# Six layers written out, each with one attention section, and FP4 rounding from exponent bits

### Which function is being tuned?

```python
def fp4_quant_dequant(x):                       # third round's feed-forward, blocks of 16
    xb = x.reshape(shape[:-1] + (shape[-1] // 16, 16))
    scale = jnp.maximum(jnp.max(jnp.abs(xb), axis=-1, keepdims=True) / 6.0, 1e-12)
    xn = xb / scale
    idx = jnp.searchsorted([0.25, 0.75, 1.25, 1.75, 2.5, 3.5, 5.0], jnp.abs(xn))
    return ([0, .5, 1, 1.5, 2, 3, 4, 6][idx] * jnp.sign(xn) * scale).reshape(shape)
...
def attn_layer(x, Wqkv, qs, ksc, Wo):           # last stage
    q, k, v = split_heads(x @ Wqkv)             # 16 heads of 64
    q, k = l2norm(q) * qs, l2norm(k) * ksc
    q = q * cos * scale + rotate_half(q) * sin * scale
    k = k * cos / scale + rotate_half(k) * sin / scale
    return merge_heads(local_attention(q, k, v)) @ Wo    # window 32, softmax over 64 keys
for i in range(6):
    x = attn_layer(shift_tokens(x), Wqkv[i], q_scale[i], k_scale[i], Wo[i]) + x
    x = ffn_layer(shift_tokens(x), ln_g[i], ln_b[i], W1[i], b1[i], W2[i], b2[i]) + x
```

### What does the change do?

It does four things. `quantize` no longer compares with seven midpoints: it divides the signed value by its block's scale, masks out the exponent bits as an integer, clamps at 1.0, multiplies by 1.5 x 2^22, and adds and subtracts that number, which rounds to the grid with the sign kept; 9 operations instead of 14, and no sign from ScalarE. The six iterations are written out as Python code, so every semaphore target and address is a constant. `project`, `local_attention` and the output product become one section, `attend`, that shares eight PSUM banks: the pipeline's first turns and sines may start before the last projection step is done, and the output product is taken batch by batch behind the last groups. An exponential on one column is issued on ScalarE ahead of the first group.

```diff
-                    STEPS = 14
-                    step, side = signal("fp4_step", STEPS), signal("fp4_sign", 2)
+                    STEPS = 9
+                    step, side = signal("fp4_step", STEPS), signal("fp4_magnitude", 1)
                     with nc.Block() as block:
                         @block.scalar
                         def _(act):
                             nc.scalar.activation(mag[:, 0:width], v, ACT.Abs).then_inc(side.sem, 1)
-                            nc.scalar.activation(sgn[:, 0:width], v, ACT.Sign).then_inc(side.sem, 1)
 
                         @block.vector
                         def _(dve):
@@ -1709,19 +1711,14 @@
                             then(nc.vector.tensor_reduce(amax[:, 0:nb], blocks(mag), AX.X, ALU.max))
                             then(nc.vector.tensor_scalar(amax[:, 0:nb], amax[:, 0:nb], 1.0 / 6.0, 1e-12, ALU.mult, ALU.max))
                             then(nc.vector.reciprocal(inv[:, 0:nb], amax[:, 0:nb]))
-                            then(nc.vector.tensor_tensor(blocks(mag), blocks(mag), of_block(inv), ALU.mult))
-
-                            dve.wait_ge(side.sem, side.at(0, 2))
-
-                            then(nc.vector.tensor_scalar(v, m, 5.0, 2.0, ALU.is_gt, ALU.mult))
-                            then(nc.vector.scalar_tensor_tensor(v, m, 3.5, v, ALU.is_gt, ALU.add))
-                            then(nc.vector.scalar_tensor_tensor(v, m, 2.5, v, ALU.is_gt, ALU.add))
-                            then(nc.vector.tensor_scalar(v, v, 2.0, None, ALU.mult))
-                            for mid in (1.75, 1.25, 0.75, 0.25):
-                                then(nc.vector.scalar_tensor_tensor(v, m, mid, v, ALU.is_gt, ALU.add))
-
-                            then(nc.vector.scalar_tensor_tensor(v, v, 0.5, sgn[:, 0:width], ALU.mult, ALU.mult))
                             v3 = v.rearrange("p (n k) -> p n k", k=FP4_BLOCK)
+                            then(nc.vector.tensor_tensor(v3, v3, of_block(inv), ALU.mult))
+
+                            then(nc.vector.tensor_scalar(m.bitcast(I32), v.bitcast(I32), EXPONENT, None, ALU.bitwise_and))
+                            then(nc.vector.tensor_scalar(m, m, 1.0, HALF_STEPS, ALU.max, ALU.mult))
+
+                            then(nc.vector.scalar_tensor_tensor(v, v, 1.0 - 2.0 ** -24, m, ALU.mult, ALU.add))
+                            then(nc.vector.tensor_tensor(v, v, m, ALU.subtract))
                             then(nc.vector.tensor_tensor(v3, v3, of_block(amax), ALU.mult))
                             assert done[0] == STEPS
...
-                with nc.Fori(0, DEPTH) as l:
-
-                    cleared = signal("shift_cleared", 1, DEPTH)
-                    turned_in = signal("shift_turned", 2, DEPTH)
-                    lower = signal("shift_lower", 2, DEPTH)
-                    upper = signal("shift_upper", 2, DEPTH)
+                for l in range(DEPTH):
+
+                    cleared = signal("shift_cleared", 1)
+                    turned_in = signal("shift_turned", 2)
...
-                    mid_in = signal("between_loads", 4 * B, DEPTH, 16)
-                    project(l, p, unit, vals, mid, mid_in, w_qkv, squares, norms, (sines, sin_table, cosines, cos_table, qk_rows, qk_cols),
-                            loaded, (vec, w1, w2, w_out, GT))
-                    local_attention(l, loaded, NLOADS, unit, vals, mid, mid_in, sin_table, cos_table, sin_rows, cos_T, qk_T, probs, flat_p,
-                                    (maxima, sums, inverse), window16)
-
-                    chunks = []
-                    for t in (0, 4):
-                        def outs(o, t=t):
-                            for q in range(4):
-                                for c in range(PAIRS):
-                                    last = nc.tensor.matmul(o[:, q * D:(q + 1) * D], unit[:, c, t + q, 0, :],
-                                                            w_out[:, c, :], start=(c == 0), stop=(c == PAIRS - 1))
-                            return last
-                        chunks.append(Chunk("dve", outs, add_to(xin, t)))
-                    chunk_block(chunks, n=l, iters=DEPTH, tag="heads_")
-
-                    shifted = signal("late_shifted", 2, DEPTH)
-                    moved = signal("late_moved", 3, DEPTH)
-                    rowed = signal("late_ones", 1, DEPTH)
+                    attend(l, p, unit, vals, mid, (sines, sin_table, cosines, cos_table, qk_rows, qk_cols), (sin_rows, cos_T, qk_T),
+                           (squares, norms), (probs, flat_p, maxima, sums, inverse, window16), (loaded, NLOADS),
+                           (vec, w_qkv, w1, w2, w_out, GT))
+
...
+            QK_BANKS, V_BANKS = (2, 3, 4, 5, 0, 1), (6, 7)
+            TURN_BANKS, SCORE_BANKS, FLIP_BANKS, HEADS_BANK = (QK_BANKS[2], QK_BANKS[3], V_BANKS[0]), (QK_BANKS[4], QK_BANKS[5]), QK_BANKS[0:2], V_BANKS[1]
+            OUT_BANKS = TURN_BANKS + SCORE_BANKS[0:1]
...
+                @block.gpsimd
+                def _(pool):
+
+                    pool.wait_ge(tabled.sem, tabled.at(0, 6))
+                    for s in range(-SINES, G + NORM):
+                        g = s + SINES
+                        if 0 <= g < G:
+                            pool.wait_ge(united.sem, united.at(0, units_of_group(g)))
+                            if g >= 2:
+
+                                pool.wait_ge(turned_sin.sem, turned_sin.at(0, g - 1))
+                            nc.gpsimd.tensor_tensor(halves(sin_rows[:, g % 2, :, :, :]), halves(tiles_of_group(g))[:, :, ::-1, :],
+                                                    sin_table[:, :, :, :, :].rearrange("p t s h (f d) -> p (t s h) f d", f=2),
+                                                    ALU.mult).then_inc(sined.sem, 1)
+                        g = s - NORM
+                        if 0 <= g < G:
+                            pool.wait_ge(inverted.sem, inverted.at(0, g + 1))
+                            part = inverse[:, g % 4, :].rearrange("p (w o) -> p w o", o=1).to_broadcast([P, BLOCKS, KEYS])
...
+                    for s in range(-TURN, G + VALUES + 1):
+                        g = s
+                        if 0 <= g < G:
+                            pe.wait_ge(rotated.sem, rotated.at(0, g + 1))
+                            if g >= 2:
+
+                                pe.wait_ge(exped.sem, exped.at(0, g - 1))
+                            else:
+
+                                pe.wait_ge(united.sem, united.at(0, 2 * STEPS - 3 + g))
+                            nc.tensor.matmul(score_bank(g), ident16[:, :], window16[:, :], start=True, stop=False)
+                            for w in range(BLOCKS):
+                                k0 = max(0, w * QB - WINDOW)
+                                first = w * KEYS + (WINDOW if w == 0 else 0)
...
+                        g = s + TURN
+                        if 0 <= g < G:
+                            c, b = group(g)
+                            if g >= 2:
+
+                                pe.wait_ge(rotated.sem, rotated.at(0, g - 1))
+                            elif g == 1:
+
+                                pe.wait_ge(v_copied.sem, v_copied.at(0, STEPS - 1))
+                            else:
+
+                                pe.wait_ge(united.sem, united.at(0, 2 * STEPS - 5))
+                            for k in range(2):
+                                for q in range(QT):
+                                    last = nc.tensor.transpose(turn_bank(g, 0)[:, (k * QT + q) * P:(k * QT + q + 1) * P],
+                                                               unit[:, c, QT * b + q, k, :], ident[:, :])
+                            last.then_inc(turned_cos.sem, 1)
+                            pe.wait_ge(sined.sem, sined.at(0, g + 1))
+                            if g >= 1:
+
+                                pe.wait_ge(cosed.sem, cosed.at(0, g))
+                            else:
+
+                                pe.wait_ge(united.sem, united.at(0, 2 * STEPS - 4))
+                            for k in range(2):
+                                for q in range(QT):
+                                    last = nc.tensor.transpose(turn_bank(g, 1)[:, (k * QT + q) * P:(k * QT + q + 1) * P],
+                                                               sin_rows[:, g % 2, q, k, :], ident[:, :])
+                            last.then_inc(turned_sin.sem, 1)
+                        b = s - VALUES - LAST - 1
+                        if b >= 0:
+
+                            pe.wait_ge(stored.sem, stored.at(0, LAST + b + 1))
+                            if b == 0:
+                                pe.wait_ge(loaded.sem, loaded.at(l, nloads))
+                                pe.wait_ge(rotated.sem, rotated.at(0, G))
+                                pe.wait_ge(exped.sem, exped.at(0, G))
+                            for q in range(QT):
+                                for c in range(PAIRS):
```

(95 more changed lines are left out.)

247 lines of the change are left out of this document (75 added, 172 removed).

### Where does the old version spend its time?

How to read it: one execution, slowest core, us unless ns; L and a number is a source line. 1 busy time by engine, 2 the same in 40 slices (tenths; PEclk the granted TensorE clock), 3 DMA queues, 4 the chain that set the end, 5 groups by cost and what they waited for, 6 DMA issues and landing times. The chain is left out here.

```text
span 3097.4 us, 61372 instructions
## 1 busy us (share of the span) xinstructions
PE 2685.4 (87%) x20645; PEld 1724.8 (56%) x20645; DVE 1887.1 (61%) x4110; ACT 1459.9 (47%) x4871; POOL 993.8 (32%) x1103
## 2 busy tenths in 40 slices
PE   5899969789899799672799979989989899899898
PEld 3555546456465465451455545746747647567376
DVE  3566656456577455557455558758578487486674
ACT  1455537227577365221355545445445355353543
POOL 0344425005366133000144423505306125043061
PEclk8899979899899899885899989999999999999999
DMA  2000000000000000000000011010010010100100
GB/s 65 1 0 0 0 8 2 26 19 2 4 1 2 30 0 0 5 8 0 26 1 0 0 49 28 2 53 12 22 42 2 30 34 2 49 15 22 42 2 28
DMA packets 42002, 49.32 MB, mean 16 GB/s; under 512 B 11963, under 2 KB 31301, under 8 KB 40838
## 3 DMA queue, kind: packets, MB, share of 16 engines
q1 hardware_dynamic: 41734, 45.89, 5.1%
HBM read 32.76 MB, written 0.52 MB: 11 GB/s over the span
## 5 line engine op out<-in xcount | busy, mean ns | idle before, releaser
L2152 POOL TENSOR_TENSOR net_sin_rows<-net_unit_qk,net_sin_table 128x512 f32<-128x512 f32 x192 | 243.1, 1269 | 680.4 <-SPq L2106 505.5
L2237 ACT ACTIVATE net_probs<-scores,net_negmax 128x96 f32<-128x96 f32 x768 | 251.7, 340 | 291.8 <-DVE net_negmax L2253 291.8
L1019 POOL TENSOR_TENSOR l_probs<-l_probs,rowinv 128x512 f32<-128x512 f32 (+2 forms) x256 | 192.3, 772 | 600.1 <-DVE rowinv L1031 599.3
L1039 DVE TENSOR_REDUCE negmax<-scores 128x1 f32<-128x508 f32 (+4 forms) x512 | 213.0, 468 | 221.7 <-PE scores L916 179.5
L1019 POOL TENSOR_TENSOR lora_probs<-lora_probs,rowinv 128x508 f32<-128x508 f32 (+1 forms) x256 | 149.5, 617 | 251.2 <-DVE rowinv L1031 251.2
L984 ACT ACTIVATE l_probs<-scores,negmax 128x512 f32<-128x512 f32 (+2 forms) x256 | 139.7, 552 | 166.9 <-DVE negmax L1039 166.2
L122 DVE COPY turned<-flip 128x512 f32<-128x512 f32 (+3 forms) x280 | 163.3, 583 | 74.1 <-PE flip L943 65.7
L2012 PE MATMUL bank<-net_w_qkv,xnT 128*128 128x512 f32 x384 | 199.6, 644 | 6.4 <-PEq L1848 6.4
L731 DVE TENSOR_REDUCE negmax<-scores 128x2 f32<-128x256 f32 (+2 forms) x192 | 157.8, 822 | 61.4 <-PE scores L639 34.9
L916 PE MATMUL scores<-kT,qM 64*128 64x512 f32 (+2 forms) x768 | 186.4, 562 | 9.1 <-ACT kT L120 4.7
L984 ACT ACTIVATE lora_probs<-scores,negmax 128x508 f32<-128x508 f32 (+1 forms) x256 | 117.9, 473 | 130.5 <-DVE negmax L1039 130.5
(11 more groups left out here) (404 smaller groups left out, 6173.2 us busy)
## 6 DMA issues: line engine op xcount, KB each, us to landing
net_w_qkv<-in_L_ffn_Wqkv SPq DMA_DIRECT2D x7, 1536.0 KB, 6.2
net_vals_between<-net_vals SPq DMA_DIRECT2D x48, 192.0 KB, 2.5
net_w_out<-in_L_ffn_Wo SPq DMA_DIRECT2D x6, 512.0 KB
net_vals_between<-net_vals SPq DMA_DIRECT2D x48, 64.0 KB, 1.9
moe_w<-in_L_ffn_w13T SPq DMA_DIRECT2D x8, 256.0 KB, 2.7
net_w<-in_L_ffn_W SPq DMA_DIRECT2D x6, 341.0 KB
moe_w<-in_L_ffn_w2T SPq DMA_DIRECT2D x8, 128.0 KB, 2.3
ctx_tok<-in_ctx SPq DMA_DIRECT2D x1, 768.0 KB, 6.6
```

What stands on the lines that cost most here:

```text
L1019: last = nc.gpsimd.tensor_tensor(own, own, rowinv[:, u * tail + w:u * tail + w + 1].to_broadcast([P, k1 - k0]), ALU.mult)
L1039: last = nc.vector.tensor_reduce(negmax[:, u * tail + w:u * tail + w + 1], scores[:, 2 * qt + h, k0:k1], AX.X, ALU.max, negate=True)
L2152: nc.gpsimd.tensor_tensor(halves(sin_rows[:, g % 2, :, :, :]), halves(tiles_of_group(g))[:, :, ::-1, :], sin_table[:, :, :, :, :].rearrang ...
L2237: last = nc.scalar.activation(prob_blocks(g)[:, w, :], score_blocks(g)[:, w, :], ACT.Exp, bias=maxima[:, g % 4, w:w + 1], accum_out=sums[: ...
```

### How fast was the old version?

| | us |
|---|---|
| median of 3 executions | 3107.61 (3104.6 to 3107.93) |
| profiled execution | 3099.19, its span 3097.4 |
| PE busy | 2685.4 (87%) |
| DVE busy | 1887.1 (61%) |
| ACT busy | 1459.9 (47%) |
| POOL busy | 993.8 (32%) |

### Did it help?

New time over old: 0.9778, so faster.

| | before | after |
|---|---|---|
| median, us | 3106.11 (3101.37 to 3107.93) | 3036.2 (3033.95 to 3039.18) |
| span of the profiled execution, us | 3097.4 | 3037.4 |
| PE busy, us | 2685.4 (87%) | 2697.1 (89%) |
| DVE busy, us | 1887.1 (61%) | 1861.4 (61%) |
| ACT busy, us | 1459.9 (47%) | 1445.9 (48%) |

The medians differ by 70 us. The ratio is 0.9778, 95% interval 0.9761 to 0.9795, which is 69 us less (64 to 74). The two profiled executions differ by 60.0 us only: the profiled one of before, 3099.19 us, was shorter than all its timed ones, and that of after, 3039.18 us, was the longest of its kernel.

The account below looks back on a forecast made before the run. The prediction took every microsecond of the two changed stages to lie on the chain that sets the end, VectorE alone bounding FP4. Terms 28 + 20 + 12 + 13 + 12 + 4 = 89 us gave 3018 us, range 2975 to 3045.

Parts of the forecast that it names:

- FP4: FP4 stage: VectorE alone bounds it; the changed operations save 15.6 us on 2816 columns and 12 on 2144, sum 28 us.
- The loop's gap: Loop end: TensorE's 4.9 us idle before a layer's first turn falls to about 1, 4 us five times, 20.
- The clock behind the gap: Layer start: turns and first projections no longer run slow at the halved clock; 2.5 us for each of five, 12.
- The front of attention: Projection to attention: with sines and first turns done early, first scores come about 2 us sooner; 12 to 15 over six layers.
- The tail: Output product behind the last group: the tail's idle holes take in the first batch, about 2 us a layer, 12.
- The steady groups: Attention's steady groups, bound by order of instructions: constants instead of register targets may shorten them; 4 us in all.
- The way to a slower kernel: Six written-out layers: instructions reach TensorE late, pausing it 20 us a layer, 120 in all, 3138 us; slower given 0.03.

### Why was the prediction right, and which of its terms were not?

The kernel became faster by 70 us, from 3106.1 to 3036.2, where 3018 was forecast with a range of 2975 to 3045. The main cause is two things on a chain without slack: VectorE's FP4 rounding lost 27.8 us of operations, and the written-out layers lost the hardware loop's gap, 5.06 us five times down to 1.05, which is 20.1 us. With the old rounding put back the changed kernel took 3063.4 us; with the loop put back its six layers took 28.0 us more in the trace, 19.8 of them in that gap. These two terms were priced rightly. The other four, 41 us together, gave 18.6, and the time lies in the range because the range was wide enough for that.

FP4, 28 us forecast: the operations gave 27.8, priced by the rows of like operations. The stage gave only 25.3, because after a shorter wait of TensorE (26.5 us instead of 38.6) the matmuls that follow ran at the halved clock for longer: 20.43 instead of 18.58 us up to the next rounding, and 18.58 with the old rounding back. The other 0.6 us was lost in the same way behind the second rounding, where 24 turns took 5.35 us instead of 4.71. The prediction took the time behind VectorE's work as fixed.

The loop's gap, 20 us forecast: 20.1. This step was right.

The clock behind the gap, 12 us forecast, was mis-sized. The prediction gave each of five layers 2.5 us, as if the clock would hold once the gap had shrunk to a section change. The eight turns did run at 2.4 instead of 1.2 GHz in all five (1.06 instead of 1.97 us), and up to the first projection matmul that gave 3.7 us. But the boundary still has two idle stretches of TensorE, 1.05 us ahead of the turns and 1.22 behind them, and in four of the five layers the projection began at 1.2 GHz all the same: 3.44 us for its first four matmuls in the third layer instead of 1.96, and 51.2 to 51.7 us for the projection instead of 49.7. In the one layer where the clock held, the gain was near the forecast 2.5: 0.7 in the turns, and 1.5 in the projection against the layers that lost it. Whether it holds varies: with the same two idle stretches it did at 18 of 25 boundaries in five kernels. With five idle-filling matmuls behind the turns the projection began at 2.4 GHz in all six layers, the first one included, where it did so in no other kernel. The Trainium skill, page "TensorE: Matmul & The Clock Gate", section "What's actually happening", says that the throttled state is the default and that activity releases it. The traces agree: behind the first layer's wait of 14.17 us the projection began at a granted clock of 0.50, and with TensorE busy throughout it went on at 1.00.

The front of attention, 12 to 15 us forecast, gave 5.8, and 3.6 of these were lost again just ahead of it. Two reasons, both shown. First, TensorE now does its first turns early and then waits 4.42 us for VectorE's first rotary product, so the clock is halved for all of the start: 5.27 us from the last product to the first maxima in five of the six layers. With 18 matmuls in that gap it was 3.73 us in every layer, 14.6 us less than before in all, which is the forecast. The prediction named this ("the clock may still fall") and put no price on it. Second, the sine products that may now start early run beside VectorE: the third one holds up a clamp (a lower bound on the norms, 128x16), 0.82 instead of 0.13 us, in each of the six layers. With that product moved behind the projection no clamp took over 0.18 us and the projection was 0.6 us shorter. The page "SBUF — State Buffer", section "Who interferes with whom", of the Trainium skill says that a VectorE operation in a two-port mode and a GpSimd operation shut each other out whole; the trace agrees, as the clamp ends 0.03 us after the sine product does. This is why the projection as a whole took 0.5 us more than before (306.6 against 306.1): the 3.6 us that the sine product cost hide what the clock gave there, an estimated 3 us.

The tail, 12 us forecast, gave 9.6, 1.6 us a layer where the prediction had 2. TensorE's idle time from the last maxima to the next stage's first matmul fell from 3.16 to 1.54 us in the first layer: the first batch's output product fills a hole of 0.57, the section change of 0.73 ahead of the output product is gone, and the gap behind it is 0.78 instead of 1.04. The other hole, 0.68 us, stayed. With projection, attention and output product as three sections again the tail took 9.6 us more.

The steady groups, 4 us forecast, gave nothing: 94.67 us for 31 steps before, 94.73 after. Register targets cost nothing there. The same section inside the loop took 94.67 as well, and 95.90 only in layers where the halved clock outlasted the first maxima by 4 us; a layer with constant targets and that same clock took 95.97.

The early exponential, which the prediction did not price, had nothing to give: before the change the load of the exponential's table was done about 5 us before the first exponential could start.

The terms add up to 89 us forecast and 64 in the traces (25.3 and 38.7); the medians differ by 70. The stages that the change does not touch vary by more than the difference between the two: up to the FP4 stage they took 1376 to 1392 us in the eight traces. The way to a slower kernel, instructions that arrive late when six layers are written out, did not come: no stretch of the written-out layers is longer than in the loop by more than 0.5 us in the sum of six.

### What carries over to other kernels?

A gap in TensorE's work cost twice here, once as time and once as clock, and moving a piece of work to the front of a gap without filling it left the second part: after merging sections, look at the granted clock of the next five microseconds, not only at the waits. Price an operation that takes another's place by a row of the same form (inputs, width), which held here to 0.3 us in 28, and then ask what the engine behind it does after the shorter wait. Here a hardware loop cost its turn-round and not its steps: 4 us an iteration beside a body of 200.

### What did the runs show of the hardware?

- The same stretch of the same program ran at a granted clock of 1.00 in one layer and 0.50 in the next, behind idle stretches of the same 1.05 and 1.22 us (projection 49.7 or 51.2 us). Over five kernels with these two stretches it was 1.00 at 18 of 25 such places. A difference of 1.5 us in one layer between two runs need not be an effect of an edit.
- A shorter idle stretch (26.5 instead of 38.6 us) was followed by a longer time at the halved clock: 20.4 to 20.7 us for the same work in six kernels with the short one, 18.6 in two with the long one. Why is open.
- The same stages, up to the FP4 stage, took 1376 to 1392 us in eight traces. Of the 12.6 us between two of them, 11 arose in one stretch of 40 us, at a granted clock of 0.57 instead of 0.79.
- A bitwise operation on 32-bit integers took VectorE what a one-input fp32 operation takes: 1.63 us for 128x2816.
- A 1.26 us GpSimd product on 128x512 delayed a VectorE operation of 0.13 us by 0.69 us.
